# The causal mask of the transposed scores as a GpSimd selection on the exponentials, and a reordered stream of attention steps

### What does this kernel compute?

```python
h = _L0_tok_ref(x, emb, W, b)
h = h + _L0_attn_ref(_layernorm(h), W_qkv, b_qkv, W_out, b_out)
h = h + _L0_ffn_ref(_layernorm(h), W1, Wg, W2, Ws1, Wsg, Ws2, gate_w, gate_b, biases)
...
# _L0_attn_ref
q, k = _rope(q), _rope(k)
attn = jnp.einsum('bihk,bjhk->bijh', q, k) * scale
causal = jnp.triu(jnp.ones((S, S), dtype=bool), 1)
attn = jnp.where(causal[None, :, :, None], MASK_FILL, attn)
attn = jax.nn.softmax(attn, axis=2)
out = jnp.einsum('bijh,bjhk->bihk', attn, v)
return out.reshape(B, S, D) @ W_out.T + b_out
```

### What was edited?

It changes four things in the attention. On diagonal blocks the second matmul, which added the mask to the transposed scores, is gone; GpSimd instead sets the masked exponentials to zero (`affine_select`) after each exponential, and `weigh` waits for it. The step `split` of ScalarE, five copies in a row, becomes one copy and four steps `top` with places of their own in the list, and the fractions of all preparation steps shift. The DMAs of the low part are issued by SyncE behind those of the high part instead of by GpSimd. The `weigh`, `sum` and `norm` of the last block of a unit move into the next unit's list.

```diff
@@ prepare
-            out = [(t, ("proj", p)) for p, t in enumerate((0.0, 0.05, 0.12, 0.2))]
-            out += [(t, ("split", p)) for p, t in enumerate((0.08, 0.13, 0.22, 0.32))]
-            for k, (start, end) in enumerate(((0.28, 0.48), (0.50, 0.91))):
+            out = [(t, ("proj", p)) for p, t in enumerate((0.0, 0.06, 0.14, 0.24))]
+            for p, t in enumerate((0.12, 0.18, 0.24, 0.34)):
+                out.append((t, ("split", p)))
+                out += [(t + 0.015 * (h + 1), ("top", (p, h))) for h in range(HPG)]
+            for k, (start, end) in enumerate(((0.33, 0.52), (0.54, 0.92))):
...
-            out += [(0.92, ("combine", 0)), (0.925, ("maxima", 0))]
+            out += [(0.925, ("combine", 0)), (0.93, ("maxima", 0))]
@@ attend
             for i in range(NB):
+                behind = (n, i - 1) if i > 0 else (n - 1, NB - 1)
                 for h in range(HPG):
-                    plan.append(("score_t", i * HPG + h))
+                    plan.append(("score_t", n, i * HPG + h))
...
-                    if h == 1 and i > 0:
-                        plan.append(("weigh", i - 1))
-                    elif h == HPG - 1 and i > 0:
-                        plan.append(("sum", i - 1))
-                        if blocks[i][1] == 0:
-                            parts = [("norm", (blocks[i - 1][0], r)) for r in range(RECS)]
-                    elif parts:
+                    if behind[0] < 0:
+                        continue
+                    if h == 1:
+                        plan.append(("weigh", *behind))
+                    elif h == HPG - 1:
+                        plan.append(("sum", *behind))
+                        if ends(behind[1]):
+                            assert not parts
+                            parts = [("norm", behind[0], (blocks[behind[1]][0], r)) for r in range(RECS)]
+                    if parts and (h % 2 == 0 or behind[0] == n):
                         plan.append(parts.pop(0))
-            plan += parts + [("weigh", NB - 1), ("sum", NB - 1)] + [("norm", (0, r)) for r in range(RECS)]
+            if n + 1 == UNITS:
+                plan += [("weigh", n, NB - 1), ("sum", n, NB - 1)] + [("norm", n, (0, r)) for r in range(RECS)]
@@ SyncE, stack
                     sp.wait_ge(hi_ok, n * PROJ + p + 1)
-                    row = 1 if j == 0 else 2
-                    for h in range(HPG):
-                        sp.dma_start(...hi...)
+                    send(hi, 1 if j == 0 else 2)
+                    sp.wait_ge(lo_ok, n * PROJ + p + 1)
+                    send(lo, 2 if j == 0 else 1)
@@ GpSimd
                         pool.tensor_tensor(lo[:, j, :], rc[:, j, :], hi[:, j, :].bitcast(F32), ALU.subtract
                                            ).then_inc(lo_ok, 1)
-                        pool.wait_ge(lo_ok, n * PROJ + p + 1)
-                        for h in range(HPG):
-                            pool.dma_start(...lo...)
+                    elif kind == "score_t" and what // HPG in diagonal:
+                        own = e[:, what % (2 * HPG), 0:P]
+                        pool.wait_ge(ex, n * NH + what + 1 + ST)
+                        pool.affine_select(out=own, in_=own, compare_op=ALU.is_ge, fill=0.0, base=0, pattern=[[1, P]],
+                                           channel_multiplier=-1).then_inc(masked, 1)
@@ TensorE, score_t
-                    diag = kt * P >= Q * QB
-                    mm = pe.matmul(sc_t[j % ST][:, 0:QB - off], k3t[...], q3t[...], start=True, stop=not diag)
-                    if diag:
-                        mm = pe.matmul(sc_t[j % ST][:, 0:P], identb[:, :], keep["mask_k"][:, :], start=False, stop=True)
-                    mm.then_inc(st, 1)
+                    pe.matmul(sc_t[j % ST][:, 0:QB - off], k3t[...], q3t[...], start=True, stop=True).then_inc(st, 1)
@@ TensorE, weigh
                         pe.wait_ge(ex, n * NH + (i + 1) * HPG + ST)
+                        if i in diagonal:
+                            pe.wait_ge(masked, (n * len(diagonal) + diagonal.index(i) + 1) * HPG)
@@ ScalarE, split
                         act.activation(hi[:, j, :], rc[:, j, :], ACT.Copy).then_inc(hi_ok, 1)
+                    elif kind == "top":
+                        (p, h), j = what, what[0] % 2
                         at = slice(p // 2 * QB, (p // 2 + 1) * QB)
-                        for h in range(HPG):
-                            act.activation((q3t, k3t)[j][0:DK, b, h, at], rc[h * DK:(h + 1) * DK, j, :], ACT.Copy
-                                           ).then_inc(top_ok, 1)
+                        act.activation((q3t, k3t)[j][0:DK, b, h, at], rc[h * DK:(h + 1) * DK, j, :], ACT.Copy
+                                       ).then_inc(top_ok, 1)
```

More of the change, by code:

```diff
@@ L428, in phase_b @@
         stacked = [[[sem(f"stacked{j}{k}{b}") for b in range(BATCH)] for k in range(2)] for j in range(2)]
-        low_in = [[[sem(f"low_in{j}{k}{b}") for b in range(BATCH)] for k in range(2)] for j in range(2)]
         v_ps = sem("v_ps")
@@ L439, in phase_b @@
         ex = sem("ex")
+        masked = sem("masked")
         pv = sem("pv")
@@ L453, in phase_b @@
         PROJ = 2 * NQ
-        STACK, LOWS = HPG * 16, HPG * 16
+        STACK = 2 * HPG * 16
         pieces = [(qt, h, s) for qt in range(TPB) for h in range(HPG) for s in range(0, (qt + 1) * P, QB)]
@@ L461, in turn, with ends @@
             return NQ - 1 - Q
+        diagonal = [i for i, (Q, kt) in enumerate(blocks) if kt * P >= Q * QB]
+        def ends(i):
+            return i == NB - 1 or blocks[i + 1][1] == 0
         def offset(i):
@@ L477, in prepare, with attend @@
                     out.append((start + (end - start) * sum(cost[:i]) / sum(cost), ("score", p)))
-            out += [(0.92, ("combine", 0)), (0.925, ("maxima", 0))]
+            out += [(0.925, ("combine", 0)), (0.93, ("maxima", 0))]
             return sorted(out, key=lambda step: step[0])
-        def attend(with_next):
-            ready = prepare() if with_next else [(0.1 + 0.2 * c, ("out_w", c)) for c in range(DC)]
+        def attend(n):
+            ready = prepare() if n + 1 < UNITS else [(0.1 + 0.2 * c, ("out_w", c)) for c in range(DC)]
@@ L484, in attend @@
             work = sum(QB - offset(i) for i in range(NB))
-            plan, at, parts = [], 0.0, []
+            plan, at = [], 0.0
+            parts = []
             for i in range(NB):
+                behind = (n, i - 1) if i > 0 else (n - 1, NB - 1)
                 for h in range(HPG):
-                    plan.append(("score_t", i * HPG + h))
+                    plan.append(("score_t", n, i * HPG + h))
                     at += (QB - offset(i)) / HPG / work
                     while ready and ready[0][0] <= at:
-                        plan.append(ready.pop(0)[1])
-                    if h == 1 and i > 0:
-                        plan.append(("weigh", i - 1))
-                    elif h == HPG - 1 and i > 0:
-                        plan.append(("sum", i - 1))
-                        if blocks[i][1] == 0:
-                            parts = [("norm", (blocks[i - 1][0], r)) for r in range(RECS)]
-                    elif parts:
+                        kind, what = ready.pop(0)[1]
+                        plan.append((kind, n if kind == "out_w" else n + 1, what))
+                    if behind[0] < 0:
[8 more added lines that the diff above has]
+                    if parts and (h % 2 == 0 or behind[0] == n):
@@ L499, in attend @@
                         plan.append(parts.pop(0))
-            assert not ready
-            plan += parts + [("weigh", NB - 1), ("sum", NB - 1)] + [("norm", (0, r)) for r in range(RECS)]
+            assert not ready and not parts
+            if n + 1 == UNITS:
+                plan += [("weigh", n, NB - 1), ("sum", n, NB - 1)] + [("norm", n, (0, r)) for r in range(RECS)]
             return plan
@@ L505, in phase_b @@
         for _, (kind, what) in prepare():
-            if kind in ("combine", "split"):
+            if kind in ("combine", "split", "top"):
                 continue
@@ L517, in units @@
             value = iter(range(TILES))
[L518 to L521, removed]
+            tops = [[("top", (p, h)) for h in range(HPG)] for p in range(PROJ)]
+            first = [("proj", 0), ("proj", 1), ("value", next(value)), ("split", 0), *tops[0], ("value", next(value)),
+                     ("proj", 2), ("split", 1), *tops[1], ("value", next(value)), ("proj", 3), ("value", next(value)),
+                     ("split", 2), *tops[2], ("value", next(value)), ("value", next(value)), ("split", 3), *tops[3]]
+            for i, (kind, what) in enumerate(s for _, s in prepare() if s[0] not in ("proj", "split", "top")):
                 if i % 2 == 0 and i // 2 < TILES - 6:
@@ L526, in units, with before @@
                 step(kind, what, *every[0])
[L527 to L531, removed]
+            for n in range(UNITS):
+                for kind, unit, what in attend(n):
```

(41 more changed lines are left out.)

### Where does the old version spend its time?

The page is one execution under the profiler, slowest core; times in us unless marked ns, Lnnn a source line. Parts: engine busy times, 40 slices in busy tenths (PEclk is TensorE's granted clock), DMA queues, the critical chain, the costliest instruction groups (busy, mean ns, idle before and its releaser), DMA issues. The chain is left out here.

```text
span 1453.5 us, 21562 instructions
## 1 busy us (share of the span) xinstructions
PE 1296.5 (89%) x6704; PEld 895.5 (62%) x6705; DVE 570.0 (39%) x1026; ACT 557.4 (38%) x994; POOL 429.0 (30%) x507
## 2 busy tenths in 40 slices
PE   4898989889898989779799787789999999999995
PEld 3564445344444444368678665578887788778884
DVE  3334657464564656234455122432223222322221
ACT  4353564645556465423332121432223222322221
POOL 7243150523315050001104463222222222322221
PEclk9655989898897989989699898899999999999998
DMA  4721020202102020042226635463334333343332
GB/s 152 32 58 37 23 59 1 59 12 49 36 24 48 13 58 2 1 153 102 88 44 85 89 39 130 127 214 58 58 58 130 58 58 58 86 102 58 58 59 37
DMA packets 64293, 94.81 MB, mean 65 GB/s; under 512 B 25238, under 2 KB 25494, under 8 KB 64100
## 3 DMA queue, kind: packets, MB, share of 16 engines
q0 software_dynamic: 20544, 41.58, 16.6%
q1 hardware_dynamic: 41380, 48.19, 12.4%
q10 hardware_dynamic: 2304, 4.20, 1.5%
HBM read 49.62 MB, written 27.37 MB: 53 GB/s over the span
## 5 line engine op out<-in xcount | busy, mean ns | idle before, releaser
L737 ACT ACTIVATE b_e<-b_sc_t 128x512 f32<-128x512 f32 (+3 forms) x384 | 179.5, 487 | 190.2 <-PE b_sc_t L671 137.9
L774 DVE TENSOR_REDUCE b_mx<-b_ring 128x1 f32<-128x512 f32 (+3 forms) x384 | 192.5, 552 | 118.9 <-PE b_ring L651 114.2
L44 PE MATMUL e_ps_y<-W,e_hh 128*128 (+1 forms) x560 | 186.0, 414 | 17.9 <-DVE e_hl L1570 13.8
L44 PE MATMUL e_ps_g<-W,e_xh 128*128 (+1 forms) x560 | 188.5, 419 | 14.3 <-DVE W L835 10.7
L668 PE MATMUL b_sc_t<-W 97*128 97x512 f32 (+3 forms) x384 | 163.0, 446 | 35.5 <-ACT b_e L737 33.0
L668 PEld LDWEIGHTS b_sc_t<-W 97*128 97x128 f32 x384 | 76.5, 203 | 178.6 <-ACT b_e L737 124.6
L44 PE MATMUL e_ps_u<-W,e_xh 128*128 (+1 forms) x560 | 172.7, 390 | 0.0
L1379 POOL DMA_INDIRECT v<-xn,e_pairs x54 | 62.3, 1153 | 319.4 <-issue 223.5
L648 PE MATMUL b_ring<-W 96*128 96x512 f32 (+3 forms) x384 | 140.6, 428 | 0.0
L1565 DVE TENSOR_TENSOR v<-e_ps_u,v 128x512 f32<-128x512 f32 x70 | 48.4, 691 | 226.0 <-PE e_ps_u L44 225.8
L1570 DVE TENSOR_TENSOR e_hl<-e_ps_h,e_hh 128x512 fp32r<-128x512 f32 x70 | 48.4, 691 | 223.9 <-ACT e_hh L1533 223.9
(11 more groups left out here) (205 smaller groups left out, 1981.6 us busy)
## 6 DMA issues: line engine op xcount, KB each, us to landing
stage<-in_w SPq DMA_DIRECT2D x14, 1024.0 KB, 10.9
W<-W SPq DMA_DIRECT2D x128, 64.0 KB, 2.0
W<-b_lo POOLq DMA_DIRECT2D x128, 64.0 KB, 2.0
stage<-in_wg SPq DMA_DIRECT2D x7, 1024.0 KB, 10.4
out<-c_h SPq DMA_DIRECT2D x16, 256.0 KB, 2.0
xn<-c_xn SPq DMA_DIRECT2D x16, 256.0 KB, 2.0
v<-xn ACTq DMA_DIRECT2D x16, 256.0 KB, 4.6
out<-v POOLq DMA_DIRECT2D x16, 256.0 KB, 6.7
```

The lines of the kernel that those rows point to most:

```text
L44: last = pe.matmul(out, l, r, start=(i == 0), stop=(i == len(terms) - 1))
L737: act.activation(e[:, j % (2 * HPG), 0:w], sc_t[j % ST][:, 0:w], ACT.Exp, scale=SCALE).then_inc(ex, 1)
L774: dve.tensor_reduce(out, ring_bank(("score", what))[:, 0:w], AXX, ALU.max).then_inc(mx_ok, 1)
```

### What were the times without the change?

| | before |
|---|---|
| median of 3 runs | 1460.6 us (1456.98 to 1463.72) |
| the profiled execution | 1455.18 us, span 1453.5 us |
| mean granted clock of TensorE | 0.901 |
| PE busy | 1296.5 us (89%) |
| DVE busy | 570.0 us (39%) |
| ACT busy | 557.4 us (38%) |
| POOL busy | 429.0 us (30%) |
| one GpSimd selection of 128x128 (making the mask, L1614) | 0.283 us |
| the attention of the 8 units | from about 124 to about 600 us |

### What was expected?

TensorE was taken to bound the kernel from 130 to 600 us, waiting only for ScalarE, 33.0 us in all. Sum: 1460.6 - 20 - 22 - 12 + 8 = 1415 us, range 1384 to 1444.

### Did it help?

Slower: a run takes 1.5% more time than it did.

The changed kernel takes 1482.67 us (median of 4, 1478.96 to 1484.59), the kernel before 1460.89 us beside it: a ratio of 1.0148, 95% interval 1.0116 to 1.0180. It is slower by 1.5%; a gain of 3% was forecast. All ratios here leave out executions more than 1.5% above the fastest of their kernel (one each in three of the experiments); medians and ranges keep them.

The account below looks back on a forecast made before the run.

Parts of the forecast that it names:

- 20 us of waits for ScalarE: Attention, 130 to 600 us: of TensorE's 33.0 us waiting for ScalarE, 20 go as the split comes later and copies alternate with exponentials.
- 22 us of low clock behind them: Attention: of some 45 us lost at a mean clock of about 0.9, 22 us go with the ScalarE waits.
- 12 us of mask products: TensorE, diagonal blocks: 256 mask products removed, worth 10 to 59 us in all; 12 us taken, nearly all hiding behind a neighbour.
- 8 us for waits behind GpSimd: Before the next-to-last block's weighing, selections queue behind a norm's multiply on GpSimd: about 1 us per unit, 8 us added.
- The moved steps: Boundary between units: already dense, so moving steps into the next unit's list gives nothing.
- slower case: GpSimd, in order, holds masks behind waits for inverted sums: about 9 us per unit, 72 against 54 saved, 1479 us; slower 0.08.
- The premise: Attention: some 45 us lost at a mean clock of about 0.9 through waits for ScalarE and the lower clock after them.
- 4 us waits: TensorE's longest wait for ScalarE, 4.01 us: ScalarE waited 2.57 us for GpSimd's rotated operand, then made five split copies, 3.2 us.

### Why was the prediction wrong?

The forecast was 1415 us: 1460.6 us less 20 us of waits for ScalarE, less 22 us of low clock behind them, less 12 us of mask products, plus 8 us for waits behind GpSimd. The moved steps were put at nothing. The changed kernel took 1482.67 us.

**The main cause.** The reordered list placed five inverses of the softmax sums on VectorE ahead of the combine, the step there that merges the row maxima of the next unit, where there had been two. TensorE waits 2.2 us for the combine in each unit, and behind four of seven such waits its granted clock averaged 0.50 to 0.55 over 18 to 26 us. With the inverses ahead of the combine back at every second step the changed kernel took 1425.3 instead of 1482.7 us, a ratio to the kernel before of 0.980 instead of 1.015, with TensorE's instructions unchanged: 3.4%, about 50 us. The wait itself accounts for 7 us of that; in the traces 86 us were lost to the lower clock with the early inverses and 34 us without. In the old list, with the mask already changed, early inverses alone made a wait of 2.0 us and cost 1.3%. Why some waits are followed by 3.4 us at the lower clock and others by some 20 us stays open.

**"The boundary between units was already dense, so the moved steps give nothing."** This is the step that failed: a term put at nothing that was worth about 50 us. Only the moved steps at the boundary were priced; that the same few lines also changed how often an inverse is placed inside a unit was not followed into VectorE's order. That VectorE is busy 39% of the time said nothing about the 6 us ahead of the combine, in which it has no gap.

**20 of the 33 us of waits for ScalarE go, and 22 of 45 us lost to the lower clock with them.** The wait for ScalarE fell by 21 us (33.0 to 11.6), as argued: the copies of the split now alternate with exponentials. But the waits moved. Besides 15.4 us for the combine there are 16.0 us for the DMA of the low part. In the trace VectorE waits 41.7 us for the spread copies before it may rotate the next operand, and the low part follows behind that; this chain is read, not tested. Starting the scores later by 0.04 of a unit removed the DMA's wait and 1.1%. All idle time rose from 33 to 47 us, and the clock loss doubled, from 43 to 86 us, instead of halving. The premise was also too large: of the 43 us before, 10.5 us were lost at the attention's start (125 to 148 us), ahead of any of the 4 us waits.

**The mask products are worth 12 us.** The mechanism was right and the term too small: with the mask alone changed TensorE's work falls by 25 us, about 0.1 us a product, twice the forecast. The kernel then took 1442.9 against 1454.1 us, a gain of 0.8%; that this is again some 12 us is chance, 12 us having come back as idle time. For the removed work also brings TensorE to the combine 0.6 us earlier, while VectorE needs as long as before. On the new list this lengthened the wait from 1.6 to 2.2 us and cost more in clock than it saved: with the mask put back on TensorE the kernel was faster, a ratio of 1.0063 against 1.0148, though slower than the kernel before.

**8 us for selections queued behind GpSimd's multiply, and a slower case in which GpSimd's order holds them back in each unit.** TensorE waited 1.5 us for the selections in all. The slower case named about the right time, 1479 us, by luck: the wait that lowers the clock was there, but on VectorE.

**Not foreseen: 10.5 us gained behind the attention.** Before, GpSimd starts the next stage 10.96 us after its last multiply and TensorE idles 16.57 us; after, 0.49 and 6.09 us. In the three kernels in which GpSimd issues the DMAs of the low part the gap is 16.6 to 17.1 us, in the five in which SyncE does, it is 6.1 us. No run moved these DMAs alone, so the cause is not shown.

The clock decides the sign here: TensorE's work fell by 26 us and its idle time rose by 14 us, so without the 43 us more of clock loss the attention would have been shorter. The Trainium skill, "TensorE: Matmul & The Clock Gate", in its section on HAM oscillation, tells of a loop whose recurring wait makes TensorE fall back to the lower clock in every turn and pay for it each time. This case agrees in kind: with three waits of 1.3 to 3.1 us a unit in place of one of 4.0 and one of 0.7 us, idle time rose by 14 us and the clock loss by 43 us.

With the inverses back and the scores later, the changed kernel took 1408.5 us, a ratio of 0.968, where the forecast of 1415 us meant 0.969. That the number is met is luck, for the terms are others: in the attention idle time is unchanged at 33 us (forecast: 12 us less), the clock loss falls by 9 us (forecast: 22) and TensorE's work by 23 us (forecast: 12), and 10.5 us come from the gap behind the attention.

### What carries over to other kernels?

When a change makes the bounding engine faster or rewrites a common list of steps, count for each other engine what now stands ahead of each result that the bounding engine waits for; a share of busy time over the whole run does not show it. Price a recurring wait with the stretch at the lower clock behind it: here 2.2 us of waiting cost 1.7 to 12 us more, while 1.2 us cost only itself. Test the parts of a combined change on both lists, since the same part can win on one and lose on the other.

### What did the runs show of the hardware?

- A wait for the combine of 2.20 us was followed by low-clock stretches of 18 to 26 us in four of seven cases, and of 3.4 us in the other three; one of 1.98 us was followed by some 7 us in five of seven cases and by none in two; those of 1.59 and 1.18 us, in the traces of the mask put back (1.59) and of the inverses later with and without later scores (1.18), left the clock at 1.00. In the long stretches TensorE was busy for 87.8 of 89 us and the clock stayed low. Identical code after identical waits gave both the long and the short stretches within one execution. Between executions the time follows the clock: with the mask back it went from 1456.1 us at a mean granted clock of 0.909 to 1476.7 us at 0.890.
- A GpSimd selection of 128x128 f32 in place took 0.294 us, 256 of them 73.9 us. Over the six traces with selections TensorE waited 1.1 to 4.4 us for them in all.
- A bf16 mask product of 128 columns has a row of 0.23 us, and the next product starts 0.04 us after it, but 256 of them were 25 us (old list) to 30 us (new list) of TensorE's time, about 0.1 us each: neither of the row's numbers was its price.
